# Causal attention with deferred softmax normalisation, inside a macaron block on eight cores

## The diff under test

Four things change in the attention phase. The maximum of a score chunk is issued as soon as that chunk's scores are done; only the last chunk waits for the mask. The transposes multiply by the identity, and each group of four waits for its own chunk of exponentials and no longer for the diagonal. The reciprocal of the row sum is applied in the last step, where the output is added to the residual stream. The K and V matmuls wait for the transposed row tiles that they read, and no longer for all 16.

```diff
+                    mk = p2marks[min(ch * 4 + 3, NT - 1)]
...
-                            wait=[kv_dg, xln_rdy[0], xln_rdy[1],
+                            wait=[kv_dg, mk[0], mk[1],
                                   gates["pa"][bi]] if ci == 0 else None,
...
-                sc_done = w.g("sT")
-                lw = L - (nch - 1) * 512
-                w.op("vector", lambda e, nch=nch, lw=lw: e.tensor_tensor(
-                    pA[nch - 1][:, lw - 128:lw], pA[nch - 1][:, lw - 128:lw],
-                    mask_sb[:], ALU.add), wait=[sc_done, gates["prevexp"][0]])
-                for ch in range(nch):
-                    W_ = min(512, L - ch * 512)
-                    w.op("vector", lambda e, ch=ch, W_=W_: e.reduce_max(
-                        cmax[:, ch:ch + 1], pA[ch][:, 0:W_], axis=AX))
+                    if ch == nch - 1:
+                        lw = L - ch * 512
+                        w.op("vector", lambda e, ch=ch, lw=lw: e.tensor_tensor(
+                            pA[ch][:, lw - 128:lw], pA[ch][:, lw - 128:lw],
+                            mask_sb[:], ALU.add),
+                            wait=[w.g("sT"), gates["prevexp"][0]])
+                    W2_ = min(512, L - ch * 512)
+                    w.op("vector", lambda e, ch=ch, W2_=W2_: e.reduce_max(
+                        cmax[:, ch:ch + 1], pA[ch][:, 0:W2_], axis=AX),
+                        wait=[w.g("sT"), gates["prevexp"][0]] if ch < nch - 1 else None)
...
                     gates["pa"][ch] = w.g("sS")
+                    exp_marks.append(w.g("sS"))
...
-                w.op("vector", lambda e: e.reciprocal(rinvp[:], rsum[:]))
-                w.op("vector", lambda e: e.tensor_scalar(
-                    diag_r[:], id_sb[:], rinvp[:, 0:1], None, ALU.mult),
-                    inc=("sV", 1), wait=[gates["prevtr"][0]])
-                dg_sv = w.g("sV")
+                w.op("vector", lambda e: e.reciprocal(rinvp[:], rsum[:]),
+                     inc=("sV", 1))
+                ri_sv = w.g("sV")
...
-                            pslot[:, 4, j * 128:(j + 1) * 128], diag_r[:],
+                            pslot[:, 4, j * 128:(j + 1) * 128], id_sb[:],
                             start=True, stop=True),
-                            wait=[dg_sv, exp_ss, gates["pt"][jb % 2]] if jj == 0 else None,
+                            wait=[exp_marks[jb], gates["pt"][jb % 2]] if jj == 0 else None,
...
-                    w.op("vector", lambda e, dh=dh, qt=qt: e.tensor_tensor(
-                        stream[:, qt, dh * 512:(dh + 1) * 512],
-                        stream[:, qt, dh * 512:(dh + 1) * 512], pY[dh][:], ALU.add),
-                        inc=("sV", 1), wait=[yt] if dh == 0 else None)
+                    w.op("vector", lambda e, dh=dh, qt=qt: e.scalar_tensor_tensor(
+                        stream[:, qt, dh * 512:(dh + 1) * 512], pY[dh][:],
+                        rinvp[:, 0:1], stream[:, qt, dh * 512:(dh + 1) * 512],
+                        ALU.mult, ALU.add),
+                        inc=("sV", 1), wait=[yt, ri_sv] if dh == 0 else None)
```

More of the change, by code:

```diff
@@ L182, in walk @@
             "prevexp": [G0],
-            "prevtr": [G0],
             "qext": [],
@@ L508, in attn_phase @@
             p2marks = ln_tr(list(range(NT)), p2_dest)
-            xln_rdy = p2marks[-1]
             for wi, wt in ((0, wk_t), (1, wv_t)):
@@ L536, in attn_phase @@
                     bank = pA[bi]
+                    mk = p2marks[tb]
                     for ci in range(DC):
@@ L541, in attn_phase @@
                             start=(ci == 0), stop=(ci == DC - 1)),
-                            wait=[gates["pa"][bi]] if ci == 0 else None,
+                            wait=[gates["pa"][bi], mk[0], mk[1]] if ci == 0 else None,
                             inc=("sT", 1) if ci == DC - 1 else None)
@@ L573, in attn_phase @@
                 nch = (L + 511) // 512
+                exp_marks = []
                 for ch in range(nch):
@@ L644, in attn_phase @@
                 yt = w.g("sT")
-                gates["prevtr"][0] = yt
                 for dh in range(2):
-                    w.op("vector", lambda e, dh=dh, qt=qt: e.tensor_tensor(
-                        stream[:, qt, dh * 512:(dh + 1) * 512],
-                        stream[:, qt, dh * 512:(dh + 1) * 512], pY[dh][:], ALU.add),
-                        inc=("sV", 1), wait=[yt] if dh == 0 else None)
+                    w.op("vector", lambda e, dh=dh, qt=qt: e.scalar_tensor_tensor(
[3 more added lines that the diff above has]
+                        inc=("sV", 1), wait=[yt, ri_sv] if dh == 0 else None)
                     gates["py"][dh] = w.g("sV")
```

## The program it belongs to

```python
x = x + 0.5 * ffn(layernorm(x))     # [16, 2048, 1024]
x = x + attn(layernorm(x))
x = x + 0.5 * ffn(layernorm(x))

def attn(x):                        # one head, D = 1024
    q, k, v = x @ w_q, x @ w_k, x @ w_v
    s = (q @ k.T) / sqrt(1024)
    s = where(causal, s, -inf)
    return softmax(s) @ v

def ffn(x):                         # weights quantised to -1, 0, 1
    return relu(x @ Wq1.T + b1) @ Wq2.T + b2
```

## Where the time went without the edit

| | before |
|---|---|
| time, two runs | 3672.66 and 3784.86 us (median 3728.76) |
| the profiled execution | 3674.95 us, span of the profiled core 3663.1 us |
| TensorE busy (matmul) | 2696.1 us, 74% |
| VectorE busy | 939.7 us, 26% |
| ScalarE busy | 540.3 us, 15% |
| chain that ended last | TensorE 70%, VectorE 12%, DMA 8%, ScalarE 5% |

### Profiler output for the unedited kernel

One profiled execution on the slowest core, in us unless ns is written; L12 is line 12 of the kernel. 1 busy time (PEld: TensorE's weight loads), 2 busy tenths in 40 slices (PEclk: granted clock), 3 DMA queues, 4 the chain that ended last, 5 costly groups with the idle time before them and its releaser, 6 DMA issues.

```text
span 3663.1 us, 41426 instructions; the slowest of 8 cores (3644.2 to 3663.1 us)
## 1 busy us (share of the span) xinstructions
PE 2696.1 (74%) x16308; PEld 1588.5 (43%) x16308; DVE 939.7 (26%) x1459; ACT 540.3 (15%) x959; POOL 12.2 (0%) x22
## 2 busy tenths in 40 slices
PE   0051598994956564998994998996875665699898
PEld 0020275483422222466473467475432222358467
DVE  2454422115222213222212222213412211321210
ACT  4130101103111112110101110102021111220110
POOL 0000000000000000000000000000000000000000
PEclk9975798996977887998997999998887787899899
DMA  6897511212010000212213131222010000121321
GB/s 182 246 292 226 183 68 47 92 47 46 1 23 1 0 0 23 72 68 93 92 70 115 58 127 47 71 90 49 1 23 0 1 1 0 58 81 47 115 92 70
DMA packets 72921, 267.09 MB, mean 73 GB/s; under 512 B 4898, under 2 KB 29731, under 8 KB 60452
## 3 DMA queue, kind: packets, MB, share of 16 engines
q1 hardware_dynamic: 64772, 235.08, 18.8%
q0 software_dynamic: 7968, 29.36, 3.3%
HBM read 243.45 MB, written 33.55 MB: 76 GB/s over the span
## 4 chain that ended last, share of the span: by engine, by line
PE 70%; DVE 12%; DMA 8%; ACT 5%; issue 4%; SPq 1%; DVEq 0%; ACTq 0%; POOLq 0%
PE pY L477 25%; PE pA L423 23%; PE pY L637 5%; PE pA L578 4%; PE pA L521 3%; PE pA L560 3%; PE pA L538 3%; DVE xm L353 2%; DVE ssum L318 2%; DMA stream<-w1t 2%; DMA stream<-w2t 2%; PE pT L361 2%; DVE amid L371 2%; ACT aw L601 2%; PE pY L482 1%
## 5 line engine op out<-in xcount | busy, mean ns | idle before, releaser
L423 PE MATMUL pA<-amid,aw 128*128 128x512 bf16 x4096 | 905.5, 385 | 213.9 <-DVE abig L437 141.6
L477 PE MATMUL pY<-aw,abig 128*128 128x256 bf16 x8192 | 945.2, 274 | 30.1 <-DVE stream L487 16.0
L477 PEld LDWEIGHTS pY<-aw,abig 128*128 128x128 bf16 x8192 | 783.9, 98 | 154.2 <-issue 34.4
L423 PEld LDWEIGHTS pA<-amid,aw 128*128 128x128 bf16 x4096 | 404.7, 99 | 712.3 <-issue 243.0
L437 DVE TENSOR_SCALAR abig<-pA,b1r_sb 128x512 bf16<-128x512 f32 x288 | 216.3, 751 | 669.7 <-PE pA L423 664.4
L487 DVE SCALAR_TENSOR_TENSOR stream<-pY,stream 128x256 f32<-128x256 f32 x256 | 108.7, 425 | 864.2 <-PE pY L482 863.9
L361 PE MATMUL pT<-id_sb,xm 128*128 128x128 bf16 x768 | 95.2, 302 | 298.2 <-DVE xm L353 298.2
L442 ACT ACTIVATE abig<-pA,b1r_sb 128x512 bf16<-128x512 f32 x224 | 154.4, 689 | 645.8 <-PE pA L423 642.1
L637 PE MATMUL pY<-abig,aw 128*128 128x512 bf16 x544 | 190.5, 509 | 78.9 <-ACT aw L629 78.9
L361 PEld LDWEIGHTS pT<-id_sb,xm 128*128 128x128 bf16 x768 | 72.8, 136 | 320.3 <-issue 320.2
L578 PE MATMUL pA<-abig,aw 128*128 128x512 bf16 (+3 forms) x640 | 150.0, 399 | 51.7 <-DVE stream L647 43.1
(11 more groups left out here) (59 smaller groups left out, 1027.1 us busy)
## 6 DMA issues: line engine op xcount, KB each, us to landing
aw<-w1q SPq DMA_DIRECT2D x56, 1024.0 KB, 4.9
aw<-w2q SPq DMA_DIRECT2D x28, 2048.0 KB, 8.3
stream<-x SPq DMA_DIRECT2D x4, 4096.0 KB, 18.3
stream<-w1t SPq DMA_DIRECT2D x32, 512.0 KB, 9.5
stream<-w2t SPq DMA_DIRECT2D x32, 512.0 KB, 6.9
out<-stream SPq DMA_DIRECT2D x4, 4096.0 KB, 14.0
amid<-w1t SPq DMA_DIRECT2D x16, 512.0 KB, 8.8
aw<-w1t SPq DMA_DIRECT2D x16, 512.0 KB, 8.6
```

The lines of the kernel that those rows point to most:

```text
L423: w.op("tensor", lambda e, stat=stat, bk=bk, ci=ci, hf=hf: e.matmul(bk[:], stat, xlng[:, 0, ci, hf * 512:(hf + 1) * 512], start=(ci == 0), ...
L477: w.op("tensor", lambda e, stat=stat, bank=bank, buf=buf, fc=fc: e.matmul(bank[:, 0:256], stat, buf[:, fc, :], start=(fc == 0), stop=False ...
```

## Expected

The prediction took latency, TensorE idling on a chain of waits in each query tile, as the bound. About 35, 44 and at most 1.9 us made about 80, from 3673 to 3593 us; 15 us of clock gave 3578, range 3530 to 3620.

## Timing with the edit

Faster: a run takes 1.9% less time than it did.

The changed kernel takes 3601.24 us in the median against 3671.8 us for the kernel before (eleven and ten runs). The ratio is 0.9811 with a 95% interval of 0.979 to 0.9832: 1.9% faster, which is 69 us, with 62 to 77 us by the interval (0.0189, 0.0168 and 0.021 of 3671.8); the interval reaches just past the line of 2%. That lies within the predicted range of 3530 to 3620 us, 23 us above the predicted 3578 us.

The account below looks back on a forecast made before the run.

Parts of the forecast that it names:

- its sum for the idle time: TensorE's waits in the query tiles: hidden maxima about 35 us, steps and early transposes off the chain about 44 us.
- Maxima under the scores: Query tiles: all maxima but the last run under later scores, 0 to 2.16 us a tile, about 35 us.
- Sum, reciprocal and diagonal off the chain, transposes under the exponentials: Between last exponential and transposes about 0.7 us leaves every tile; with first transposes hidden in multi-chunk tiles, about 44 us.
- The other exponentials stay exposed: Query tiles: ScalarE issues all exponentials before the first eviction, so V's matmuls can't start earlier; no gain counted.
- Finer K and V waits: K and V matmuls waiting only for the row tiles they read can give 1.9 us at most.
- A gap some 4 us shorter in the long tiles may spare part of that; I put 15 us on it: Granted clock falls in TensorE's gap and stays near 0.5 for 5 us of matmuls; sparing part gives 15 us, uncertainly.
- The other side: Clock falls as before and denser work costs clock in feed-forward stages; about half the sum remains, 3630 us.
- The chance of 0.68 for more than 2%: Whole kernel: faster by over 2% has chance 0.68, within 2% 0.30, slower by over 2% 0.02.

## Review

### Why the prediction was nearly right, and where it was off

**The main cause.** The kernel became 1.9% faster because VectorE's short steps between the scores and V's matmuls of a query tile (all maxima but the last, the row sum, the reciprocal, the diagonal), and the first transposes, left the path on which TensorE waited. With the change but for its finer K and V waits, TensorE's idle time in the two loops over query tiles fell from 310.7 to 237.5 us, by 73.2 us, and the kernel took 72 us less than the one before (ratio 0.9803, 65 to 79 us). On the profiled core the matmuls in the loops were busy 5.6 us longer, so the loops became 67.6 us shorter. The prediction said this, and its sum for the idle time was right: 35 us from hidden maxima and 44 us from the shorter tail, 79 us; the wait for the transposes fell by 95.6 us (179.0 to 83.4) and that for their eviction rose by 17.9 us (78.9 to 96.8), a net of 77.7 us. Each of the eight cores shows these waits within 2.2 us.

**Maxima under the scores: right.** Forecast 35 us; with the maxima alone moved, TensorE's wait lost 32.5 us and the time 37 us (30 to 44).

**Sum, reciprocal and diagonal off the chain, transposes under the exponentials: right.** Forecast 44 us of idle time; with that part alone the waits lost 45.7 us and the time 44 us (35 to 53). With the transposes held back until the last exponential the waits lost 25.8 us, so some 20 us of it come from the early transposes.

**The other exponentials stay exposed: right.** ScalarE executes all exponentials of a query tile before the first eviction. In the last query tile the first transposes were done 1.6 us before their eviction began. That is why V's wait rose from 78.9 to 96.8 us; with the normalisation deferred but the transposes held back until the last exponential, it was 80.8 us (78.9 us on a core with all matmul records). An eviction ahead of the later exponentials, or on another engine, was not tried.

**Finer K and V waits: right.** At most 1.9 us were forecast; without them the kernel's ratio, 0.9803, was no worse than with them, 0.9811.

**The step that failed: "A gap some 4 us shorter in the long tiles may spare part of that; I put 15 us on it".** That is the time that V's matmuls lose behind the gap, where the clock has fallen. In the whole change the clock gave nothing back. In the last query tile the stretch from the last score to V's first matmul shrank from 9.8 to 5.8 us, and V's first matmuls still ran at the lower level. Windows of this stretch, of V's first eight matmuls and of the next eight in the kernel before: window, length, busy us of PE, PEld, DVE, ACT, POOL, then the granted clock.

```profile
3094.30:3104.10 9.80, 0.59 (x4) 0.38 (x5) 3.95 (x10) 3.71 (x9) 0.00 (x0) 0.64 0.00 0
3104.10:3107.57 3.47, 3.47 (x11) 1.33 (x12) 0.00 (x0) 0.00 (x0) 0.00 (x0) 0.53 0.00 0
3108.82:3110.71 1.89, 1.89 (x11) 0.94 (x12) 0.00 (x0) 0.00 (x0) 0.00 (x0) 1.00 0.04 9
```

The same three windows in the change without its K and V part:

```profile
3022.80:3028.60 5.80, 0.58 (x4) 0.35 (x4) 1.62 (x6) 3.70 (x9) 0.00 (x0) 0.71 0.00 0
3028.64:3032.18 3.54, 3.54 (x11) 1.31 (x12) 0.00 (x0) 0.00 (x0) 0.00 (x0) 0.52 0.00 0
3033.44:3035.32 1.88, 1.88 (x11) 0.93 (x12) 0.00 (x0) 0.00 (x0) 0.00 (x0) 1.00 0.00 0
```

V's first eight matmuls took 3.47 us at a granted clock of 0.53 before and 3.54 us at 0.52 after, and the next eight 1.9 us at 1.00 in both: of the two levels, 1.2 and 2.4 GHz, the first eight ran almost wholly at the lower and the next at the higher. Over all eight profiled cores V's matmuls had a mean of 508 to 515 ns before and 503 to 517 ns after. The Trainium skill, page "TensorE: Matmul & The Clock Gate", section "Part 1: The HAM clock gate", says that the lower level is what an idle array falls back to and that activity releases it. These rows agree: behind both gaps, each with four transposes in it, V began at the lower level.

Parts of the change alone did get some clock back. Scores, V and transposes were busy 378.8 us in the mean of six cores before; with only the maxima moved, and with the normalisation deferred but the transposes held back until the last exponential, they were busy 370.6 us, 8 us less each. With the normalisation deferred and the transposes released by chunk it was 378.8 us, and with both parts of the change 377.9 us. So a shorter gap can spare some clock, but in the whole change it spared none, and why the early transposes go with this stays open.

**A cost that the sum left out.** The last step, which adds a query tile's output to the residual stream, now multiplies by a per-row value while it adds, and each of its 64 instructions took 751 instead of 687 ns: 64 x 0.064 = 4.1 us, and the next scores' wait for it rose from 43.1 to 47.2 us. With the clock's 15 us struck from the predicted gain of 95 us, and these 4 us taken off, 76 us remain, within the measured 62 to 77.

**The other side.** The strongest way to a smaller gain was that the clock falls just as before and that denser work costs clock in the feed-forward stages, at 3630 us. The first came true. The feared loss in the feed-forward stages did not come: their matmuls were busy 905.5 and 945.2 us before, 908.5 and 946.4 us after. The chance of 0.68 for more than 2% leaned on the clock term; without it the forecast is 3593 us, 2.2% faster, and with the 4 us of the last step 2.1%, close to the 2% line, where the result came out.

### What to carry to other kernels

Where an engine waits on a chain of short steps, add up the steps that leave the chain, and then ask in each engine's program order what now stands ahead of the next step: here 17.9 of 95.6 us only moved from the wait for transposes to the wait for their eviction. Put no gain on a recovering clock before a trace has shown it: in the last query tile a gap of 5.8 us cost as many slow matmuls as one of 9.8 us. When an operation is swapped for one that takes an operand more, read its price from another row of the same profile.

### What the runs showed of the hardware that was not expected

A per-partition scalar costs VectorE about 60 ns on a 512-wide operand from PSUM. Groups of VectorE in the change without its K and V part: line, engine, operation, names, shapes, count, then busy us and the mean ns of one, then idle us.

```profile
L436 DVE TENSOR_SCALAR abig<-pA,b1r_sb 128x512 bf16<-128x512 f32 x288 | 216.2, 751 | 671.5 <-PE pA L422 666.2
...
L646 DVE SCALAR_TENSOR_TENSOR stream<-pY,rinvp,stream 128x512 f32<-128x512 f32 x64 | 48.1, 751 | 282.7 <-PE pY L637 281.6
L565 DVE CAST aw<-pA 128x512 bf16<-128x512 f32 x64 | 44.3, 692 | 210.1 <-PE pA L559 209.9
```

Both instructions with such a scalar (b1r_sb, rinvp) take 751 ns, the plain cast 692 ns, and the plain addition in the kernel before took 687 ns. Both also carry out two operations and not one, but a second operation with a constant in place of the per-row scalar costs nothing that shows. Groups of VectorE in the kernel before:

```profile
L487 DVE SCALAR_TENSOR_TENSOR stream<-pY,stream 128x256 f32<-128x256 f32 x256 | 108.7, 425 | 864.2 <-PE pY L482 863.9
L587 DVE TENSOR_TENSOR pA<-pA,mask_sb 128x128 f32<-128x128 f32 x32 | 9.6, 300 | 164.2 <-PE pA L578 164.2
L647 DVE TENSOR_TENSOR stream<-stream,pY 128x512 f32<-128x512 f32 x64 | 44.0, 687 | 315.1 <-PE pY L637 314.0
```

The plain additions of 128 and 512 columns put one of 256 columns at an estimated 429 ns between them, and the instruction of 256 columns that multiplies by a constant and adds takes 425 ns. So the 60 ns go with the per-row scalar. The bias instruction stood in the page of the kernel before with the same 751 ns, so the 4 us could have been foreseen.

TensorE's clock did not follow the length of the gap in one direction. The two variants that took 32.5 and 25.8 us of waits away and kept all transposes behind the last exponential had V matmuls of 491 to 507 ns over all cores, against 508 to 515 ns before. The two that release the transposes by chunk took 45.7 and 77.7 us of waits away and had 498 to 517 ns. No run here shows why.
